# Linear attention with a gated FFN: chunk states taken once and summed by a scan, and another order of work in each pair of heads

### What is the reference?

```
# X: (16, 512, 128) f32; 16 heads of 64; FFN of 384
xn = layernorm(X)
q, k, v = heads(xn @ Wq.T), heads(xn @ Wk.T), heads(xn @ Wv.T)
q = q / max_n |q|;  k = k / max_n |k|            # per batch and head
kv  = cumsum(k[..., :, None] * v[..., None, :])  # over the tokens n
num = cumsum(v) + einsum('nd,nde->ne', q, kv)
den = arange(1, n + 1) + einsum('nd,nd->n', q, cumsum(k))
s = (num / den) @ Wo.T + bo
g = silu(ffn(xn))                                # silu(gate) * up, then down
out = X + s * g
```

### Which lines change?

The state of each chunk is computed once, in 18 matmuls of 66 columns, where before chunk j was added to the states j to 2 at once (198, 132 and 66 columns). The running sums over the three chunks are made by a new scan on VectorE into SBUF, from which the hi and lo parts are then taken. The projection of unit u-2 is placed ahead of the state product instead of between the two halves of the own-chunk product. In the first pair the order of the weights' preparation, of the value projections and of the layer norm statistics of row 1 is different. In the tail the last outputs are transposed on TensorE in place of two transposing DMAs.

```diff
# TensorE, states(u)
-                            mm = pe.matmul(st_ps[h * DH:(h + 1) * DH, j:3],
-                                           k_tok[:, k_part, j, h * DH:(h + 1) * DH],
-                                           moving.to_broadcast([P, 3 - j, VE]),
-                                           start=(j == 0 and p == 0), stop=(j == 2 and p == 2),
+                            mm = pe.matmul(st_ps[h * DH:(h + 1) * DH, j], k_tok[:, k_part, j, h * DH:(h + 1) * DH],
+                                           v_part[:, half, j, 2 * pair + h, :], start=(p == 0), stop=(p == 2),
                                            skip_group_check=True)
# ScalarE, copy_state(u)
-                act.wait_ge(state_ps, u + 1)
+                act.wait_ge(state_sums_ready, u + 1)
-                act.activation(state_hi[:, :, :], st_ps, ACT.Copy).then_inc(state_hi_ready, 1)
+                act.activation(state_hi[:, :, :], state_sums_view, ACT.Copy).then_inc(state_hi_ready, 1)
# VectorE
+            def sum_states(u):
+                dve.wait_ge(state_ps, u + 1)
+                if some(u):
+                    dve.wait_ge(state_hi_ready, u)
+                dve.tensor_tensor_scan(state_sums[:, :], carry[:, :], b_t[:, 0:3 * VE], 0.0, ALU.mult, ALU.add)\
+                    .then_inc(state_sums_ready, 1)
...
-                dve.tensor_tensor(state_lo[:, :, :], st_ps, state_hi[:, :, :], ALU.subtract).then_inc(state_lo_ready, 1)
+                dve.tensor_tensor(state_lo[:, :, :], state_sums_view, state_hi[:, :, :], ALU.subtract).then_inc(state_lo_ready, 1)
# VectorE, the body of a unit
                         split_values(0, t - 4, NP * b + 5 + t, b_x[:, :])
+                    sum_states(u)
                     split_state(u)
# TensorE, the body of a unit
+                    if not (first and t < 2):
+                        project_out(u - 2)
                     attend_before(u)
...
                     attend_own(u, 0, half, pair)
-                    if first and t == 0:
-                        scale_of_columns()
...
-                    if not (first and t < 2):
-                        project_out(u - 2)
                     attend_own(u, 1, half, pair)
# VectorE, first pair: layer norm statistics of row 1
-                    if t == 0 and first:
-                        ln_statistics(1)
-                        ln_moments(1)
...
                     if first and t == 0:
                         split_sums(0, 1)
+                        ln_statistics(1)
+                        ln_moments(1)
# TensorE, before the first pair
-            qk_weights(1)
             project_qk(0)
+            spread_scale(1)
             sum_xn(0)
+            v_weights(1)
+            values(0, 0, 0, first_banks[0])
             norms(0)
+            pe.wait_ge(scale_step, 1)
+            values(0, 0, 1, first_banks[1])
             spread_norms(0)
# TensorE, tail
             project_out(NB * NP - 2)
+            pe.wait_ge(o_ready, NB * NP)
+            for c in range(C):
+                mm = pe.transpose(b_q[:, c * P:(c + 1) * P],
+                                  o[:, (NB * NP - 1) % 2, c].rearrange("p h e -> p (h e)"), ident[:, :])
+            mm.then_inc(oT_ps_last, 1)
             project_out(NB * NP - 1)
# ScalarE and VectorE, tail
-            copy_outputs(NB * NP - 1)
+            act.wait_ge(oT_ps_last, 1)
+            act.wait_ge(y_part, NB * NP - 2)
+            act.activation(oT_hi[:, (NB * NP - 1) % 2], b_q[:, :].rearrange("p (c q) -> p c q", c=C), ACT.Copy)\
+                .then_inc(oT_hi_last, 1)
...
+            dve.tensor_tensor(oT_lo[:, last_turned], b_q[:, :].rearrange("p (c q) -> p c q", c=C),
+                              oT_hi[:, last_turned], ALU.subtract).then_inc(oT_lo_last, 1)
```

More of the change, by code:

```diff
@@ L158, in build @@
         v_lo = sb("v_lo", [P, 2, C, NP, VE], F16)
+        carry = sb("carry", [P, VE * 3])
+        state_sums = sb("state_sums", [P, VE * 3])
         state_hi = sb("state_hi", [P, 3, VE], F16)
@@ L188, in build @@
         norm_max_ps = b_n[:, 262:263]
-        st_ps = b_t[:, 0:3 * VE].rearrange("p (c e) -> p c e", c=3)
+        col_sums = b_t[:, 384:512]
+        st_ps = b_t[:, 0:3 * VE].rearrange("p (e c) -> p c e", c=3)
+        state_sums_view = state_sums[:, :].rearrange("p (e c) -> p c e", c=3)
         wv_in = sem("wv_in")
@@ L233, in build @@
         v_filled = sem("v_filled")
+        carry_filled = sem("carry_filled")
         stats_done = sem("stats_done")
@@ L270, in build @@
         state_ps = sem("state_ps")
+        state_sums_ready = sem("state_sums_ready")
         state_hi_ready = sem("state_hi_ready")
@@ L283, in build @@
         oT_lo_in = [sem("oT_lo_in0"), sem("oT_lo_in1")]
+        oT_ps_last = sem("oT_ps_last")
+        oT_hi_last = sem("oT_hi_last")
+        oT_lo_last = sem("oT_lo_last")
         y_part = sem("y_part")
@@ L389, in _ @@
             batches(body)
-            turn_outputs_hi(NB * NP - 1)
-            turn_outputs_lo(NB * NP - 1)
             store(NB - 1)
@@ L476, in _ @@
             pool.memset(v_lo[:, :, :, :, DH:VE], 0.0).then_inc(v_filled, 1)
+            carry_view = carry[:, :].rearrange("p (e c) -> p e c", c=3)
+            pool.memset(carry_view[:, :, 0:1], 0.0).then_inc(carry_filled, 1)
+            pool.memset(carry_view[:, :, 1:3], 1.0).then_inc(carry_filled, 1)
             pool.memset(vs[:, :, :, :], 0.0).then_inc(rows_filled, 1)
@@ L495, in _ @@
                     .then_inc(rows_ready, 1)
+            pool.wait_ge(wo_in, 32)
+            pool.wait_ge(scale_step, 6)
+            pool.tensor_tensor(wo_s[:, :, :], wo[:, :, :],
+                               scale_up[:, :].bitcast(F32).rearrange("p (t o) -> p t o", o=1).to_broadcast([P, NP, D]),
+                               ALU.mult).then_inc(wo_scaled, 1)
             invert_norms(0)
@@ L502, in _ @@
                 pool.tensor_tensor(lo, w, hi, ALU.subtract).then_inc(ffn_lo_ready, 1)
[L503 to L507, removed]
             def body(b, first, last):
@@ L534, in _ @@
             scale_gate(NB - 1)
-            outputs_lo(NB * NP - 1)
         CONSTS = 23
@@ L568, in project_qk @@
                 t = n % NP
+                if n == 0:
+                    pe.wait_ge(wq_hi_ready, 1)
+                    pe.wait_ge(wq_lo_ready, 1)
                 if some(n):
@@ L571, in project_qk @@
                 split_product(b_q[:, :], tile(wq_p, t), x_of(n // NP)).then_inc(q_ps, 1)
+                if n == 0:
+                    pe.wait_ge(wk_hi_ready, 1)
+                    pe.wait_ge(wk_lo_ready, 1)
                 if some(n):
@@ L601, in states @@
                         for h in range(2):
-                            moving = v_part[:, half, j, 2 * pair + h, :].rearrange("p (o e) -> p o e", o=1)
-                            mm = pe.matmul(st_ps[h * DH:(h + 1) * DH, j:3],
-                                           k_tok[:, k_part, j, h * DH:(h + 1) * DH],
-                                           moving.to_broadcast([P, 3 - j, VE]),
-                                           start=(j == 0 and p == 0), stop=(j == 2 and p == 2),
+                            mm = pe.matmul(st_ps[h * DH:(h + 1) * DH, j], k_tok[:, k_part, j, h * DH:(h + 1) * DH],
+                                           v_part[:, half, j, 2 * pair + h, :], start=(p == 0), stop=(p == 2),
                                            skip_group_check=True)
@@ L653, in project_out @@
                 mixed_before = u // NP
-                pe.wait_ge(oT_hi_in[u % 2], 16 * (u // 2 + 1))
-                pe.wait_ge(oT_lo_in[u % 2], 16 * (u // 2 + 1))
+                if u == NB * NP - 1:
+                    pe.wait_ge(oT_lo_last, 1)
+                else:
+                    pe.wait_ge(oT_hi_in[u % 2], 16 * (u // 2 + 1))
+                    pe.wait_ge(oT_lo_in[u % 2], 16 * (u // 2 + 1))
                 if t == 0 and some(mixed_before):
@@ L707, in x_turned, with scale_of_columns @@
                     pe.wait_ge(x_lo_ready, 1)
+            def scale_of_columns():
+                pe.wait_ge(wo_sq_ready, 1)
+                for t in range(NP):
+                    mm = pe.matmul(col_sums, ones_b[:, :], wo_sq[:, t, :], start=(t == 0), stop=(t == NP - 1),
+                                   skip_group_check=True)
+                mm.then_inc(col_sq_ps, 1)
             pe.wait_ge(fill_ready, 2)
@@ L723, in _, with spread_scale @@
             pe.wait_ge(pool_const, CONSTS)
-            for i in range(2):
+            def spread_scale(i):
                 pe.wait_ge(diag_ready, i + 1)
@@ L728, in _ @@
                     .then_inc(down_ps, 1)
+            spread_scale(0)
             x_turned(0)
-            qk_weights(1)
             project_qk(0)
+            spread_scale(1)
             sum_xn(0)
+            v_weights(1)
+            values(0, 0, 0, first_banks[0])
             norms(0)
+            pe.wait_ge(scale_step, 1)
+            values(0, 0, 1, first_banks[1])
             spread_norms(0)
```

(40 more changed lines are left out.)

### What does the profiler show before the change?

The page is one execution under the profiler, slowest core; times in us unless marked ns, Lnnn a source line. Parts: engine busy times, 40 slices in busy tenths (PEclk is TensorE's granted clock), DMA queues, the critical chain, the costliest instruction groups (busy, mean ns, idle before and its releaser), DMA issues.

```text
span 1082.6 us, 38185 instructions
## 1 busy us (share of the span) xinstructions
PE 1003.6 (93%) x15050; PEld 587.4 (54%) x15050; DVE 810.4 (75%) x1816; ACT 739.4 (68%) x1345; POOL 645.8 (60%) x664
## 2 busy tenths in 40 slices
PE   5689999999999999999999999999999999999995
PEld 2345555555555555555555555555556555555553
DVE  6877777877777777787777778777777777777763
ACT  4566766776777766767766767667777677677662
POOL 4555656665665665665655656655656556566564
PEclk8989999999999999999999999999999999999998
DMA  4122343524334242332424234262433434243332
GB/s 133 29 60 60 63 92 57 106 53 97 65 63 95 58 96 59 71 88 62 96 58 99 58 69 93 57 100 58 79 81 63 92 58 97 60 73 78 60 81 56
DMA packets 289906, 80.45 MB, mean 74 GB/s; under 512 B 263104, under 2 KB 289344, under 8 KB 289728
## 3 DMA queue, kind: packets, MB, share of 16 engines
q1 hardware_dynamic: 289728, 78.00, 35.9%
HBM read 11.08 MB, written 4.19 MB: 14 GB/s over the span
## 4 chain that ended last, share of the span: by engine, by line
PE 72%; DVE 10%; issue 9%; DMA 3%; POOL 3%; SPq 2%; ACT 1%; POOLq 0%; ACTq 0%; DVEq 0%
PE b_s L647 8%; PE b_s L620 7%; PE b_t L603 6%; PE b_n L587 5%; PE b_s L640 5%; PE b_n L593 3%; PE b_n L543 3%; PE b_n L544 3%; PE b_n L545 3%; PE b_s L629 3%; PE b_y L543 2%; PE b_y L544 2%; PE b_y L545 2%; PE b_x L543 2%; DVE weights L1065 2%
## 5 line engine op out<-in xcount | busy, mean ns | idle before, releaser
L426 POOL TENSOR_TENSOR w_lo<-weights,w_hi 128x512 f16<-128x512 f32 x256 | 296.7, 1159 | 398.5 <-ACT w_hi L870 398.4
L1065 DVE SCALAR_TENSOR_TENSOR weights<-b_s,causal 128x512 f32<-128x512 f32 x256 | 176.7, 690 | 74.4 <-PE b_s L620 72.4
L870 ACT ACTIVATE w_hi<-weights 128x512 f16<-128x512 f32 x256 | 161.2, 630 | 64.0 <-DVE weights L1065 63.5
L839 ACT ACTIVATE q_sq<-b_q 128x512 f32<-128x512 f32 x128 | 76.4, 597 | 157.3 <-PE b_q L545 157.3
L1094 DVE SCALAR_TENSOR_TENSOR q_lo<-b_q,norm_inv,q_hi 128x512 f16<-128x512 f32 x128 | 96.1, 751 | 85.5 <-ACT q_hi L851 85.5
L432 POOL TENSOR_TENSOR o_lo<-o,o_hi 128x512 f16<-128x512 f32 x128 | 148.3, 1159 | 1.8 <-ACT o_hi L883 1.8
L851 ACT ACTIVATE q_hi<-b_q,norm_inv 128x512 f16<-128x512 f32 x128 | 87.9, 687 | 48.5 <-POOL norm_inv L419 48.3
L647 PE MATMUL b_s<-v_hi,w_hi 128*128 128x66 f16 x1024 | 120.0, 194 | 0.1
L647 PE MATMUL b_s<-v_lo,w_hi 128*128 128x66 f16 x1024 | 119.2, 193 | 0.0
L647 PE MATMUL b_s<-v_hi,w_lo 128*128 128x66 f16 x1024 | 118.4, 193 | 0.0
L647 PEld LDWEIGHTS b_s<-v_hi,w_hi 128*128 128x128 f16 x1024 | 93.7, 97 | 31.4 <-issue 12.8
(11 more groups left out here) (218 smaller groups left out, 2870.5 us busy)
## 6 DMA issues: line engine op xcount, KB each, us to landing
x_in<-X SPq DMA_DIRECT2D x16, 256.0 KB, 4.2
x_res<-X SPq DMA_DIRECT2D x16, 256.0 KB, 4.3
out<-out_sb SPq DMA_DIRECT2D x16, 256.0 KB, 3.0
k_tok<-k_hi SPq DMA_TRANSPOSE x128, 2.3
k_tok<-k_lo SPq DMA_TRANSPOSE x128, 2.4
oT_hi<-o_hi SPq DMA_TRANSPOSE x128, 2.5
oT_lo<-o_lo SPq DMA_TRANSPOSE x128, 2.4
wv<-WvT SPq DMA_DIRECT2D x1, 512.0 KB, 4.1
```

Source lines behind the costliest of these rows:

```text
L426: pool.tensor_tensor(w_lo[:, h], weights[:, h], w_hi[:, h], ALU.subtract).then_inc(w_lo_ready[h], 1)
L870: act.activation(w_hi[:, h], weights[:, h], ACT.Copy).then_inc(w_hi_ready[h], 1)
L1065: dve.scalar_tensor_tensor(out=weights[:, h], in0=b_s_both[:, h].rearrange("p (c q) -> p c q", c=C), scalar=W_SCALE, in1=causal_all, op0=A ...
```

### What were the times without the change?

| what | value |
|---|---|
| median time | 1084.15 us (1083.97 to 1090.87) |
| the profiled execution's own time, span | 1084.34 us, 1082.6 us |
| PE busy | 1003.6 us (93%) |
| DVE busy | 810.4 us (75%) |
| ACT busy, POOL busy | 739.4 us (68%), 645.8 us (60%) |
| chain that ended last | PE 72%, DVE 10%, issue 9%, DMA 3% |
| granted TensorE clock, mean | 0.986 |
| longest waits of PE, first pairs | 7.7 us for DVE's o (scores), 3.3 us for norm_cols (the spread of the norms), 2.7 us for down_diag, 1.2 us for wo_sq |
| one row of the batch in the middle (reciprocal of t=0 to the next) | 430.32 to 494.74 us, 64.42 us |
| tail: the last transposing DMA of o_lo on the chain | starts at 1073.31, 2.45 us |

### What was predicted before the run?

The prediction took TensorE to set the pace, with VectorE close behind. From 1084 us it took 8 us for the units, 6 us before the first pair's end and 2 us in the tail: 1068 us, range 1053 to 1083 us.

### Faster or slower?

The edit cost 7.3% of the run time.

The changed kernel takes 1164.83 us in the median (1163.3 to 1168.6), against 1084.86 us: a ratio of 1.0735, with a 95% interval of 1.0693 to 1.0776. It is 80 us slower. The ratios given with the experiments are to the kernel before, run again beside them (1086.09 or 1087.23 us).

The account below looks back on a forecast made before the run.

Parts of the forecast that it names:

- state_lo was kept at 0.36 us: VectorE's state_lo, 198 wide: its earlier 0.36 us served, with v_lo's 0.69 us, to bound the scan; no lengthening was counted.
- a gain of TensorE: State matmuls in each unit: 594 streamed columns instead of 1188 save 0.25 us, up to 0.35 us without the accumulation.
- the delay by the scan: Between v_lo and state_hi: q_hi slips 0.15 to 0.4 us; units with VectorE just on time lose at most 0.2 us.
- the two ends: Work before the first pair ends, 6 us gained, and the tail, 2 us gained.
- the order of work before and in the first pair: Moving row 1 statistics removes most of the 3.3 us norm_cols wait; down_diag and wo_sq may give 2 to 3 us.
- the tail: End of the kernel: transposes, one copy and one subtraction replace copy, GpSimd subtraction and the 2.45 us DMA, saving 2 us.
- The projection ahead of the state product: In each unit on TensorE: it covers the longer wait for state_lo; no separate size was given.
- the counter-case of the forecast: A scan near 0.69 us or slower delays q_hi 0.4 us in every unit: about 1092 us; slower by over 1%, chance 0.10.

### Why was the prediction wrong?

The forecast was 1068 us, 16 us faster; the kernel became 80 us slower. Three steps failed: state_lo was kept at 0.36 us and hidden in the wait for q_hi, a gain of TensorE was set against the delay by the scan, and 8 us were counted at the two ends.

**Main cause.** The running sums make a chain on VectorE's path that the unit cannot hide: the scan, ScalarE's state_hi, VectorE's state_lo, and behind it q_lo, k_lo and the next normalisation. The largest part, 40 us, is state_lo, which now reads two operands from SBUF at a moment when GpSimd reads SBUF too. With everything else of the change in place but the chunk states used without a scan, the kernel took 1087.9 us (ratio 1.0022 to the kernel before, which took 1086 us beside it). With the scan writing its sums to PSUM it took 1115.5 us (1.0253). With the sums in SBUF but state_lo fed from the chunk states in PSUM, so without the sums, it took 1126.3 us (1.0362), and as changed 1164.8 us (1.0735). So of 80 us the scan and its waits cost 25 us, the slower state_hi from SBUF 12 us, and state_lo with two SBUF operands 40 us; by the intervals each share is good to 4 to 7 us. In the traces of these kernels the way from v_lo to q_lo grew from 1.89 us to 2.15, 2.28 and 2.43 us in the median.

**The collision was not foreseen.** The forecast took state_lo as 0.36 us, its time before, when its first operand came from PSUM. With both operands in SBUF it took 0.840 us in the mean, though the arithmetic is the same. 122 of 128 were over 0.52 us, and each of those ended 0.23 to 0.24 us after a GpSimd instruction had ended; with one operand in PSUM and the same overlap with GpSimd none was longer than 0.367 us. It is not the read of SBUF as such: with state_lo reading a weight in SBUF in the kernel before, the 108 that started during a two-column GpSimd instruction took 0.366 us in the median, and 17 of the 20 that started inside a 512-wide one were long. GpSimd paid too: in the changed kernel its o_lo, next in line, went from 1.159 to 1.277 us. The Trainium skill bears on this with its page "SBUF — State Buffer", section "Who interferes with whom": a VectorE instruction with two SBUF inputs contends with a GpSimd instruction that reads SBUF, the shared port pair is an exclusive lock, and the order of issue decides who blocks. By that rule state_lo waits for the GpSimd instruction ahead of it, and the trace agrees, with the 0.24 us. That is less than the 0.36 us of an undisturbed state_lo, so a part of it ran before the recorded end; which part the trace does not show. And a 0.70 us norm_inv of two columns, though it reads SBUF, held up none of the 108, which the rule as it stands would not lead one to expect.

**The path was right up to q_hi, and wrong behind it.** The forecast let state_hi slip by 0.56 to 0.86 us and q_hi by 0.15 to 0.4 us. Measured from the start of v_lo they slipped by 0.75 and 0.41 us (medians). But it priced this at a loss of 0.1 to 0.2 us in some units and a gain in others, because it set a gain of TensorE against it that did not come. With state_lo out of the collision, the kernel of 1126.3 us lost 39 us, 0.31 us a unit: what the forecast had for q_hi, with nothing set against it. Behind q_hi it took state_lo to stay hidden in the 0.7 us in which VectorE waited for q_hi. The scan (0.56 us) used that up, and behind it VectorE stood idle for another 0.54 us until state_hi had passed ScalarE, because state_lo comes next in its program. In the changed kernel state_lo then ended 2.49 us behind the start of v_lo, after q_hi (2.24 us); fed from PSUM it ended at 2.07 us, ahead of q_hi. The wait for q_hi fell from 85.5 to 1.4 us in total, and a wait of 68.8 us for state_hi took its place. Of the scan's length the Trainium skill has a rule, on the page "DVE: opcode table, instruction layouts, handler registers and perf-mode slots", section "6. Datapath and trigger behaviour": the built-in scan runs at half throughput. The trace agrees in direction: 0.56 us against 0.36 us for a subtraction as wide.

**The gain on TensorE did not come.** The forecast gave 0.25 us a unit for 594 streamed columns in place of 1188, and up to 0.1 us more for the accumulation, which no run shows. From the first state matmul to the next product it was 0.644 us before, and 0.641 us after. The runs with wide and narrow matmuls and no scan differ by 2 us, within their intervals. The traces show where the columns went. The last pairs of state matmuls in the kernel before, without the weight loads (x4 is the last pair of 132 columns and the first of 66 in one row):

```profile
506.47 0.25 PE L603 MATMUL b_t<-v_hi,k_tok 128*64 128x132 f16 x4
506.56 0.20 PE L603 MATMUL b_t<-v_lo,k_tok 128*64 128x66 f16 x2
506.58 0.20 PE L603 MATMUL b_t<-v_hi,k_tok 128*64 128x66 f16 x2
```

There pairs (one matmul for each head) of 198, 132 and 66 columns followed each other after 0.085, 0.057 and 0.030 us, the medians of 128 units. In the changed kernel pairs of 66 columns followed each other after 0.057 us, as slowly as the 132-column ones. Nine of them take the 0.52 us that three of each wide form take. At 0.030 us a pair they would take 0.27 us, and the 0.25 us of the forecast would have been there (an estimate). What differs between the two 66-column forms is where they write: the kernel before fills neighbouring columns of the PSUM bank, the changed one every third, so that the scan finds the three chunks side by side. No run changed this layout alone, so that it is the cause is likely but not shown.

**The ends gave nothing.** The forecast had 6 us for the order of work before and in the first pair and 2 us for the tail. With wide states and the new order the kernel took 1089.9 us, ratio 1.0027 [1.0 to 1.0054]. In its trace the first normalisation starts at 42.86 us, against 42.39 us before: the waits of 3.3 us for norm_cols and 2.7 us for down_diag had gone, but TensorE now waited 4.0 us for col_sq and 3.3 us for wq_lo. In the tail, from the last normalisation to the end of the span, 12.3 us became 10.9 us, and the last unit ahead of it grew from 8.3 to 9.6 us.

**What was right.** The projection ahead of the state product does cover part of the wait for state_lo. With the narrow matmuls, the scan and the sums in SBUF put into the kernel before, in its old order, it took 1237.1 us, ratio 1.1385. So the new order is worth (1.1385 - 1.0735) x 1086 = 71 us once the state is late, and TensorE's wait for state_lo differs by as much, 160.5 against 89.3 us. Some of the 71 us can be the clock, which was at 1.2 GHz for 65.8 us of the span with the old order and for 30.7 us with the new one. With the states as before, the same cover was worth nothing: TensorE's wait for state_lo fell from 11.0 to 0.4 us, and its wait for the normalised output rose from 8.8 to 24.2 us. And the counter-case of the forecast named the place, a scan that delays every unit, but gave it 1092 us.

### What carries over to other kernels?

Moving an intermediate from PSUM to SBUF changes what its readers compete with: look at which engine is busy at the moment when an instruction with two SBUF operands will start, and if it is GpSimd with a wide one, keep one operand in PSUM. A step put between two engines on a path costs its length, the handover and the idle time of the engine whose program stands behind it, so follow the path to the next instruction that all wait for, not only to the first slack. And before counting on fewer streamed columns, take the pace of the narrow form from a trace, with the output laid out as it will be.

### What did the runs show that I had not expected?

- A scan of 198 columns took 0.555 us into SBUF and 0.564 us into PSUM.
- state_hi, ScalarE's copy of 198 columns, took 0.317 us from PSUM, with the three chunks apart or interleaved, 0.335 us from the PSUM columns that the scan had written, and 0.472 us from SBUF (interleaved).
- The same VectorE subtraction with two SBUF operands ranged from 0.424 to 1.371 us with GpSimd at wide work, and took 0.366 us in the median beside a GpSimd instruction of two columns.
- Pairs of state matmuls of 66 columns followed each other after 0.030 us where they wrote neighbouring PSUM columns, and after 0.057 us where they wrote every third.
